# Layer norms move from VectorE to ScalarE, a product of the first feed-forward layer is shared with GpSimd, and eight PSUM banks are dealt out anew

## The diff under test

In the first layer the four layer norms are applied by ScalarE, as scale and bias of an activation, in place of VectorE; GpSimd works out the bias with two more small operations, and the input's norm is done a batch earlier. The score banks go from four to two, the banks for transposed probabilities from one to two, the banks for granules from two to three, and each granule gets a new bank. ScalarE copies z ahead of the transposed probabilities. In f0u every third hidden tile is scaled out of PSUM by ScalarE and multiplied by GpSimd, the absolute maximum takes three hidden tiles in one reduce, and the loops are unrolled. In f0d the residual is added one batch later. In f1c ScalarE rounds tile m+1 after the high part of tile m, not before it.

```diff
@@ -159,13 +159,13 @@
-    SC = 4
-    granules = [(0, "H2", -2, 0), (1, "H3", -2, 1), (2, "CT", 1, 0), (3, "Y", -2, 1), (4, "XT", 1, 0), (5, "Y", -2, 1),
-                (6, "O", -1, 0), (8, "K", 1, 1), (9, "Q", 1, 0), (10, "V", 1, 1), (12, "X5", -1, 0), (14, "H0", -1, 0),
-                (15, "H1", -1, 1)]
-    LN_X, LN_O, LN_Y, LN_OUT = (1, 2), (7, 8), (6, 10), (13, 14)
-    MUL_G1, ADD_BE1, ADD_XN, MUL_G2, ADD_BE2, ADD_B2 = 8, 9, 10, 11, 12, 13
+    SC = 2
+
+    granules = [(0, "H2", -2, 0), (1, "H3", -2, 1), (2, "CT", 1, 2), (3, "Y", -2, 0), (4, "XT", 1, 1), (5, "Y", -2, 0),
+                (6, "O", -1, 2), (8, "K", 1, 0), (9, "Q", 1, 1), (10, "V", 1, 2), (12, "X5", -1, 0), (14, "H0", -1, 1),
+                (15, "H1", -1, 2)]
+    LN_X, LN_O, LN_Y, LN_OUT = (12, 13, 13), (7, 8, 8), (6, 7, 7), (13, 14, 14)
+    MUL_G2, MUL_G1, ADD_BE1, ADD_XN, ADD_BE2, ADD_B2, MAXIMUM = 8, 9, 10, 11, 12, 15, 15
...
         ps_scores = [t.ps(f"ps_scores{i}", [P, TT, S]) for i in range(SC)]
-        ps_pT = t.ps("ps_pT", [P, TT, TT, P])
+        ps_pT = [t.ps(f"ps_pT{i}", [P, TT, TT, P]) for i in range(2)]
         ps_z = t.ps("ps_z", [P, 512])
-        ps_misc = [t.ps(f"ps_misc{i}", [P, 512]) for i in range(2)]
+        ps_misc = [t.ps(f"ps_misc{i}", [P, 512]) for i in range(3)]
 
...
-                    pe.wait_ge(done[users[j]], b.at(off - back)(1, 1))
+                    if users[j] == "O":
+                        pe.wait_ge(x5_normal, b.at(off - back)(TT, TT))
+                    else:
+                        pe.wait_ge(done[users[j]], b.at(off - back)(1, 1))
...
+                            pe.wait_ge(pT_done, b.at()(STEPS, s - 4))
+                                    last = nc.tensor.transpose(ps_pT[r % 2][:, kt, qt, :],
...
+                def normalize(b, off, n, dst, src, ready):
+                    act.wait_ge(shift_done[n], b.at(off)(1, 1))
+                    for tt in range(TT):
+                        nc.scalar.activation(dst[:, tt, :], src[:, tt, :], ACT.Identity, bias=shift[:, n, tt:tt + 1],
+                                             scale=rstd[:, n, tt:tt + 1]).then_inc(ready, 1)
+
+                def background(b, s):
+                    if s == LN_Y[2] and b.on(-2):
+                        normalize(b, -2, 2, y, y, y_normal)
+                    if s == LN_O[2] and b.on(-1):
+
+                        act.wait_ge(full["X5"], b.at(-1)(1, 0))
+                        act.wait_ge(x5_b2_done, b.at(-1)(1, 0))
+                        normalize(b, -1, 1, x5, ps_misc[bank_of["O"]][:, :].rearrange("p (t d) -> p t d", d=D), x5_normal)
+                    if s == LN_X[2] and b.on(2):
+
+                        act.wait_ge(full["XT"], b.at(-1)(1, 1))
+                        act.wait_ge(x5_done, b.at(-1)(1, 1))
+                        normalize(b, 2, 0, xn[:, b.batch(2) % 3], x[:, b.par(2)], xn_done)
+                    if s == LN_OUT[2] and b.on(-2):
+                        par = b.par(-2)
+                        act.wait_ge(xn_stored[par], b.alternate(-2)(0))
+                        act.wait_ge(absmax_step, b.at(-4)(2, 1))
+                        normalize(b, -2, 3, xn_new[:, par], x_new[:, par], xn_new_normal)
...
+                        exists, r = step(b, s - 6)
+                        if exists and r % HPT == HPT - 1:
+                            z, off = r // HPT, -1 if s < 6 else 0
+                            act.wait_ge(z_full, b.at(off)(ZT, z + 1))
+                            if z == 0:
+
+                                act.wait_ge(full["O"], b.at(off)(1, 0))
+                            nc.scalar.copy(zT[0][:, z, :], ps_z[:, 0:S]).then_inc(z_hi_done, 1)
...
-                            nc.scalar.copy(pT[:, z % ZB, :, place, :], ps_pT[:].rearrange("p k q c -> p k (q c)")).then_inc(pT_done, 1)
-                        exists, r = step(b, s - 6)
-                        if exists and r % HPT == HPT - 1:
-                            z, off = r // HPT, -1 if s < 6 else 0
-                            act.wait_ge(z_full, b.at(off)(ZT, z + 1))
-                            if z == 0:
-
-                                act.wait_ge(full["O"], b.at(off)(1, 0))
-                            nc.scalar.copy(zT[0][:, z, :], ps_z[:, 0:S]).then_inc(z_hi_done, 1)
+                            nc.scalar.copy(pT[:, z % ZB, :, place, :], ps_pT[r % 2][:].rearrange("p k q c -> p k (q c)")).then_inc(pT_done, 1)
...
+                        background(b, s)
...
-                def normalize(b, off, n, dst, src, ready):
-
-                    dve.wait_ge(rstd_done[n], b.at(off)(1, 1))
-                    for tt in range(TT):
-                        nc.vector.tensor_scalar(dst[:, tt, :], src[:, tt, :], mean_var[:, n, tt, 0:1],
-                                                rstd[:, n, tt:tt + 1], ALU.subtract, ALU.mult).then_inc(ready, 1)
-                    dve.wait_ge(ready, b.at(off)(TT, TT))
...
-                    if s == LN_Y[1] and b.on(-2):
-                        normalize(b, -2, 2, y, y, y_normal)
...
-                    if s == LN_O[1] and b.on(-1):
-
-                        dve.wait_ge(full["X5"], b.at(-1)(1, 0))
-                        dve.wait_ge(x5_b2_done, b.at(-1)(1, 0))
-                        normalize(b, -1, 1, x5, ps_misc[bank_of["O"]][:, :].rearrange("p (t d) -> p t d", d=D), x5_normal)
-                        dve.sem_inc(done["O"], 1)
-                    if s == LN_X[0] and b.on(1):
-                        dve.wait_ge(x_loaded[b.par(1)], b.alternate(1)(16))
-                        statistics(b, 1, 0, x[:, b.par(1)])
-                    if s == LN_X[1] and b.on(1):
-
-                        dve.wait_ge(full["XT"], b.at(-1)(1, 0))
-                        dve.wait_ge(x5_done, b.at(-1)(1, 0))
-                        normalize(b, 1, 0, xn[:, b.batch(1) % 3], x[:, b.par(1)], xn_done)
+                    if s == LN_X[0] and b.on(2):
+                        dve.wait_ge(x_loaded[b.par(2)], b.alternate(2)(16))
+                        statistics(b, 2, 0, x[:, b.par(2)])
...
-                    if s == LN_OUT[1] and b.on(-2):
+                    if s == MAXIMUM and b.on(-2):
                         par, at = b.par(-2), b.at(-2)
-                        dve.wait_ge(xn_stored[par], b.alternate(-2)(0))
-                        normalize(b, -2, 3, xn_new[:, par], x_new[:, par], xn_new_normal)
-                        dve.sem_inc(xn_new_done, 1)
+                        dve.wait_ge(xn_new_normal, at(TT, TT))
                         nc.vector.tensor_reduce(tile_max[:], flat(xn_new[:, par]), axis=AX.X, op=ALU.max,
...
+                nc.gpsimd.memset(zeros[:], 0.0).then_inc(zeroed, 1)
+                pool.wait_ge(zeroed, 2)
+
                 def inverse_deviation(b, off, n):
                     pool.wait_ge(mean_var_done[n], b.at(off)(TT, TT))
                     nc.gpsimd.tensor_tensor(var_eps[:, n, :], mean_var[:, n, :, 1], eps_tile[:], ALU.add).then_inc(var_eps_done[n], 1)
                     pool.wait_ge(var_eps_done[n], b.at(off)(1, 1))
                     nc.gpsimd.tensor_tensor(rstd[:, n, :], var_eps[:, n, :], minus_half[:], ALU.pow).then_inc(rstd_done[n], 1)
+                    pool.wait_ge(rstd_done[n], b.at(off)(1, 1))
+                    nc.gpsimd.tensor_tensor(mean_rstd[:, n, :], mean_var[:, n, :, 0], rstd[:, n, :], ALU.mult).then_inc(mean_rstd_done[n], 1)
+                    pool.wait_ge(mean_rstd_done[n], b.at(off)(1, 1))
+                    nc.gpsimd.tensor_tensor(shift[:, n, :], zeros[:], mean_rstd[:, n, :], ALU.subtract).then_inc(shift_done[n], 1)
 
                 def body(b):
                     row = lambda n: rows[n][:].unsqueeze(1).broadcast_to([P, TT, D])
...
-                                dve.wait_ge(up_full, at(IT, j + 1))
-                                dve.wait_ge(silu_done, at(IT, j + 1))
-                                nc.vector.scalar_tensor_tensor(h[:, j, tok], ps_u[j % 3][:], out_scale["up"][:, j:j + 1],
-                                                               silu[:, j % 2, :], ALU.mult, ALU.mult).then_inc(h_done, 1)
-                                if j:
-                                    tile_maximum(b, j - 1)
...
+                        for j in range(IT):
+                            k = IT * n + j
+                            act.wait_ge(gate_full, k + 1)
+                            if k >= SR:
+                                act.wait_ge(h_dve_done, dve_tiles(k - SR))
+                                if pool_tiles(k - SR):
+                                    act.wait_ge(h_pool_done, pool_tiles(k - SR))
+                            nc.scalar.activation(silu[:, k % SR, :], ps_g[j % 3][:], ACT.Silu, bias=0.0,
+                                                 scale=out_scale["gate"][:, j:j + 1]).then_inc(silu_done, 1)
+                            if by_pool(k):
+                                act.wait_ge(up_full, k + 1)
+                                nc.scalar.activation(h[:, j, tok(n)], ps_u[j % 3][:], ACT.Copy, bias=0.0,
```

(122 more changed lines are left out.)

181 lines of the change are left out of this document (63 added, 118 removed).

## What the kernel has to compute

```python
x = x + tanh(g_xattn[0]) * L0_xattn(layernorm(x), ctx, ctx, mask, ...)
x = x + tanh(g_ffn[0]) * L0_ffn(layernorm(x), ...)
x = x + tanh(g_xattn[1]) * L1_xattn(layernorm(x), ctx, ctx, ...)
x = x + tanh(g_ffn[1]) * L1_ffn(layernorm(x), ...)

def L0_xattn(q, k, v, ...):            # 16 heads of 16
    p = softmax((q @ Wq)(k @ Wk)^T / sqrt(16) + mask)
    z = (p @ (v @ Wv)) @ Wd
    x = layernorm(z) * g1 + be1 + q
    return layernorm(relu(x @ W1 + b1) @ W2 + b2 + x) * g2 + be2

def L0_ffn(x, ...):                    # fq: to 8 bits and back, one scale from max|x| of the whole tensor
    xq = fq(x)
    h = fq(silu(xq @ fq_w(w_gate).T) * (xq @ fq_w(w_up).T))
    return h @ fq_w(w_down).T

def L1_ffn(x, ...):                    # its last stage
    return qdq16(o) @ dequant(w_down).T
```

## The kernel as it stood

| | before |
|---|---|
| time, median of 3 | 4301.66 us (4290.87 to 4302.56) |
| the profiled execution, its own time | 4297.95 us |
| span of its trace | 4296.2 us |
| busy over the whole span | PE 85%, DVE 64%, ACT 60%, POOL 35% |
| first layer, 1500 us from 200 to 1700 | PE 1239.88 us busy, DVE 1028.13, ACT 898.51, POOL 804.52; mean granted clock 0.92 |
| wide attention, 1600 us from 2200 to 3800 | PE 1479.47 us busy; mean granted clock 0.97 |
| f1c, mean of one 128x768 operation | ACT round 936 ns, ACT high part 817 ns, DVE low part 957 ns |
| matmuls of 256 columns in one granule at 1000 us | start about 0.12 us apart |

### One profiled run, no edit

One profiled execution on the slowest core, in us unless ns is written; L12 is line 12 of the kernel. 1 busy time (PEld: TensorE's weight loads), 2 busy tenths in 40 slices (PEclk: granted clock), 3 DMA queues, 4 the chain that ended last, 5 costly groups with the idle time before them and its releaser, 6 DMA issues. The chain is left out here.

```text
span 4296.2 us, 89341 instructions
## 1 busy us (share of the span) xinstructions
PE 3651.6 (85%) x30924; PEld 3110.9 (72%) x30924; DVE 2763.7 (64%) x7058; ACT 2594.0 (60%) x6648; POOL 1493.2 (35%) x1622
## 2 busy tenths in 40 slices
PE   5988888888888873755999999999999985977988
PEld 4777777777777761334888888888888875977978
DVE  4676777767776755784555555565555545678854
ACT  4666666666666643553666666666666652477765
POOL 3555555555555540001333333333333330000000
PEclk8999999999999986897999999999999996999999
DMA  2010001000010001141000100010001003432333
GB/s 68 16 36 26 26 26 38 26 26 26 28 36 26 21 21 64 39 153 66 26 26 31 33 26 26 27 37 26 26 26 35 24 17 131 156 104 86 121 101 96
DMA packets 178704, 209.23 MB, mean 49 GB/s; under 512 B 13153, under 2 KB 151137, under 8 KB 178274
## 3 DMA queue, kind: packets, MB, share of 16 engines
q1 hardware_dynamic: 178274, 203.68, 14.7%
HBM read 133.37 MB, written 70.25 MB: 47 GB/s over the span
## 5 line engine op out<-in xcount | busy, mean ns | idle before, releaser
L1096 POOL TENSOR_TENSOR a_probs<-a_exps,a_inv_sums 128x512 f32<-128x512 f32 x512 | 535.4, 1046 | 802.9 <-DVE a_inv_sums L1069 798.4
L661 POOL TENSOR_TENSOR a_probs<-a_exps,a_inv_sums 128x512 f32<-128x512 f32 x512 | 538.5, 1052 | 568.6 <-DVE a_inv_sums L634 567.7
L506 ACT ACTIVATE a_exps<-a_scores_masked,a_minus_max 128x256 f32<-128x256 f32 x1024 | 514.5, 506 | 297.1 <-DVE a_minus_max L615 296.0
L974 ACT ACTIVATE a_exps<-a_ps_scores,a_minus_max 128x256 f32<-128x256 f32 x1024 | 480.1, 479 | 182.2 <-DVE a_minus_max L1052 182.2
L615 DVE CUSTOM_DVE_ANT_0 a_scores_masked<-a_ps_scores,a_minus_mask 128x256 f32<-128x256 f32 x1024 | 390.9, 419 | 151.2 <-PE a_ps_scores L406 125.4
L960 ACT COPY a_pT<-a_ps_pT 128x512 f32<-128x512 f32 x512 | 301.8, 589 | 291.5 <-PE a_ps_pT L915 287.0
L492 ACT COPY a_pT<-a_ps_pT 128x512 f32<-128x512 f32 x512 | 296.9, 580 | 243.7 <-PE a_ps_pT L441 243.4
L441 PE MATMUL a_ps_pT<-c_ident,a_probs 128*128 128x128 f32 x2048 | 341.5, 291 | 111.9 <-POOL a_probs L661 68.5
L441 PEld LDWEIGHTS a_ps_pT<-c_ident,a_probs 128*128 128x128 f32 x2048 | 230.7, 146 | 197.2 <-POOL a_probs L661 110.0
L915 PE MATMUL a_ps_pT<-c_ident,a_probs 128*128 128x128 f32 x2048 | 323.1, 280 | 34.5 <-ACT a_pT L960 34.4
L1052 DVE TENSOR_REDUCE a_minus_max<-a_ps_scores 128x2 f32<-128x512 f32 x512 | 344.2, 676 | 4.3 <-PE a_ps_scores L880 3.0
(11 more groups left out here) (328 smaller groups left out, 12406.2 us busy)
## 6 DMA issues: line engine op xcount, KB each, us to landing
a_ctx<-in_ctx SPq DMA_DIRECT2D x64, 256.0 KB, 3.2
x<-a_x_new SPq DMA_DIRECT2D x64, 256.0 KB, 2.1
xn<-a_xn_new SPq DMA_DIRECT2D x64, 256.0 KB, 2.2
f1u_xT_hi<-xT_dram SPq DMA_DIRECT2D x64, 256.0 KB, 2.6
f1u_xT_lo<-xT_dram SPq DMA_DIRECT2D x64, 256.0 KB, 2.9
a_x<-in_x SPq DMA_DIRECT2D x32, 256.0 KB, 3.8
a_x_res<-in_x SPq DMA_DIRECT2D x32, 256.0 KB, 3.0
f0u_xn<-xn SPq DMA_DIRECT2D x16, 512.0 KB, 3.7
```

The source lines that it names most:

```text
L506: nc.scalar.activation(exps[:, s % EB, qt, :], scores_masked[:, s % MB, qt, :], ACT.Exp, bias=minus_max[:, s % SB, qt:qt + 1], scale=-1.0, ...
L661: nc.gpsimd.tensor_tensor(probs[:, r % PB], exps[:, r % EB], inv_sums[:, r % SB, :].unsqueeze(2).broadcast_to([P, TT, S]), ALU.mult).then_ ...
L974: nc.scalar.activation(exps[:, s % EB, qt, :], ps_scores[s % SC][:, qt, :], ACT.Exp, bias=minus_max[:, s % SB, qt:qt + 1], scale=1.0, accu ...
L1096: nc.gpsimd.tensor_tensor(probs[:, r % PB], exps[:, r % EB], inv_sums[:, r % SB, :].unsqueeze(2).broadcast_to([P, TT, S]), ALU.mult).then_ ...
```

## Expected

The prediction took TensorE to bound the first layer, VectorE f0u and f0d, and a three-operation ring f1c; 85 + 30 + 4 + 36 = 155 us off 4302 gave 4146 us, 8 in 10 between 4070 and 4225.

## Timing with the edit

The kernel now needs 4.4% less time.

The changed kernel takes 4104.98 us (median of 4, 4098.97 to 4110.6), beside 4296.26 us for the kernel before in the same comparison: a ratio of 0.9558, 95% interval 0.9539 to 0.9577. That is 191 us off, against 155 forecast.

What follows compares the result with a forecast made beforehand.

Steps and rivals of the forecast that it cites:

- What sets the pace of the first layer: First layer: TensorE sets the pace, busy 1240 of 1500 us at clock 0.92; the rest are short waits.
- Three waits go because of the new banks, 85 us: First layer: TensorE's waits for H0's low part, ScalarE's copy and O's norm go, 122 us in 1400; 85 us taken.
- the other two waits: First layer: TensorE's waits for ScalarE's copy of transposed probabilities (35.4 us) and for O's norm (29.0 us) should go.
- Two score banks make TensorE wait for the maxima: First layer, counter-case: ScalarE's added work delays VectorE's maxima; 0.7 us on 256 pairs, 4325 us; slower given 0.03.
- The moved norms are a cost on ScalarE, not a gain: First layer: ScalarE, busy 60%, gets eight more activations a batch, some 4 us of 50.
- f0u, 30 us: f0u: VectorE sets the pace; fewer products and maxima shorten a chunk from 10 us, 30 us over 16 chunks.
- The 7.8 us: f0u: VectorE's forecast time per chunk, with four products and two maxima over three tiles.
- f1c, 36 us: f1c: rounding overlaps the low part, breaking a 2710 ns ring; TensorE takes over at 2.15 us a tile, 36 us.
- f0d, 4 us: f0d: bounded by VectorE's own work, which stays; a gain of 4 us.

## Review

### Why the prediction held in its number and missed in its main cause

**What sets the pace of the first layer.** The prediction said TensorE and its short waits. That is so: of the 3.7 us that a batch became shorter, fewer waits of TensorE give 1.3 and its faster clock 2.4.

**Three waits go because of the new banks, 85 us.** This is the step that failed: it let three kinds of TensorE's waits go because each part of the work had another PSUM bank, and took the first layer's gain from that. The size was near (112.2 us), the cause was not; that the time fell into the range is in part luck. The main cause of the measured outcome is in the list of slots, the fixed order of each engine's work in a batch. The maximum of the output's norm on VectorE and the addition of the bias b2 on GpSimd went from slots 14 and 13 to slot 15: the maximum behind the low part of H0, the addition behind the last products of the softmax. With these two moved alone in the old first layer it ended 68.5 us earlier. With all banks as before and the norms on VectorE, but the whole new list, the kernel took 4130.8 us, and some 87 of the 112 us were there. With the new banks, the new list and the norms on VectorE it took 4100.1 us; with the two entries then put back at their old slots, 4204.6, and only 13 of the 112 us were left, new banks and all.

The rows named the wait truly: H2, a part of the feed-forward block that shared a PSUM bank with H0, waited 50.3 us in 1200 for H0's low part. The prediction took the shared bank for the reason, where the low part was late. With H0 and H2 on one bank again and all else as changed, the kernel took 4112.4 us and the wait was 0.2 us. With the two entries at their old slots and the norms on VectorE the new banks did take the wait away (30.8 us with the old banks), but the time moved by only 5 us, which the intervals do not separate: a late VectorE then held up TensorE at the score banks (142.7 us in 1200).

The banks are worth what the other two waits are. The second bank for transposed probabilities is worth 40 us by the times and 36 by the ratios (4144.7 without it), and the third granule bank 14 or 11, too near to the noise to be sure (4119.2). Both together with the old score banks are worth 75 (4179.5 with all banks as before), and with the norms on VectorE 31. The prediction said that the next user of O's bank now comes two steps later; before it was Q in slot 9, now it is V in slot 10, which is one. The wait is gone from the rows all the same.

Three things stay open. The two entries were not put back with the norms on ScalarE, as the changed kernel has them; what is shown with the norms on VectorE is taken over to it, as it takes the same time (intervals 0.9527 to 0.9563 and 0.9539 to 0.9577). With the entries put back, b2's addition also ran beside the input's norm on VectorE and slowed it (942 ns instead of 408), a pair that neither the kernel before nor the changed one has, so a part of the 104 us between 4100.1 and 4204.6 may not hold for the changed kernel. And the two were not moved one without the other, so how the effect divides between them is not known.

**The clock.** The sum had no term for it, and it is the larger half. Before, two waits of 1.83 and 2.11 us fell within five microseconds, and behind them the granted clock went from 1.00 to 0.50. From 200 to 1400 us there is one such stretch in each of 25 batches, some five microseconds long in the mean; the mean clock is 0.95, where after it is 1.00. Mean clocks between the two levels are mixtures of them: around this stall the windows of 2 us show 1.00 ahead of it and 0.50 behind it, and 0.66 and 0.63 only where the clock changes. The Trainium skill, "TensorE: Matmul & The Clock Gate", Part 1, names these two levels of the gate, 1.2 GHz and 2.4 GHz. The trace agrees as to one being half of the other. A mean of 0.95 over 1200 us is 60 us of work lost, about as much as the largest kind of wait in that window (54.6 us).

**Two score banks make TensorE wait for the maxima.** This was named as the way to the other side, at 0.7 us a pair. The wait came, 55.2 us in 1200, about 0.25 us on each of some 220 pairs: at 56 places VectorE was behind, at the others not. With the new banks, the norms on VectorE and the two entries put back it was 142.7 us. So the way is real, but what opened it was VectorE's own work and not, as the sentence had it, ScalarE's.

**The moved norms are a cost on ScalarE, not a gain.** Right with the old banks, where they cost 49 us (4130.8 with the norms on VectorE, 4179.5 on ScalarE). With the new banks the difference can't be measured (4100.1 and 4105.0).

**f0u, 30 us.** The mechanism was right (VectorE sets the pace, and gets less work), the size was not: 53.1 us. The sum does not follow from its own terms either, as 10 less 7.8 us over 16 chunks are 35 us. Before, a chunk took 10.4 us, not 10 (96 products start from 1683.7 to 1847.7 us, six a chunk), and after it takes 6.8, not 7.8 (from 1570.6 to 1677.8 us, 15.7 chunks). The groups by line of this stage after:

```profile
L1353 ACT ACTIVATE f0u_silu<-f0u_ps_g,f_out_scale_gate 128x512 f32<-128x512 f32 x96 | 65.2, 704 | 5.4 <-PE f0u_ps_g L1324 5.4
...
L1379 DVE TENSOR_REDUCE f0u_tile_max<-f_h 128x1 f32<-128x1536 f32 x32 | 55.7, 1744 | 0.0
L1403 DVE SCALAR_TENSOR_TENSOR f_h<-f0u_ps_u,f_out_scale_up,f0u_silu 128x512 f32<-128x512 f32 x64 | 45.1, 745 | 6.8 <-PE f0u_ps_u L1324 3.9 <-ACT f0u_silu L1353 2.9
```

One maximum over three tiles takes 1744 ns where three took 3 x 676 = 2028, and VectorE's idle time before the products fell from 30.5 us over the whole stage to 6.8. VectorE is busy 106 of the 112 us from 1568 to 1680, and ScalarE 105. The 7.8 us took three single maxima for one over three tiles, 0.6 us a chunk too much, and added durations as if every operation stood alone: 64 products of 745 ns are 47.7 us, and VectorE was busy with them for 45.1.

**f1c, 36 us.** 29.6 us came, with the mechanism as said: a tile's rounding, high part and low part ran one behind the other in a ring, and now the rounding of the next tile overlaps the low part. The three groups after:

```profile
L1943 DVE TENSOR_TENSOR f1c_o_lo<-f1c_o,f1c_o_hi 128x768 fp32r<-128x768 int16 x64 | 61.2, 958 | 29.8 <-ACT f1c_o_hi L1921 29.8
L1912 ACT ACTIVATE f1c_o<-f_big,c_scales 128x768 int16<-128x768 f32 x64 | 59.6, 932 | 6.3 <-DVE c_scales L1937 6.0 <-DVE f1c_o_lo L1943 0.4
L1921 ACT CAST f1c_o_hi<-f1c_o 128x768 fp32r<-128x768 int16 x64 | 53.3, 834 | 37.5 <-PE f1c_ps L73 37.5
```

VectorE's wait for the high part fell from 84.0 to 29.8 us, ScalarE's rounding no longer waits for VectorE (63.6 to 0.4), and the high part waits for TensorE instead, 37.5 us: the ring is broken and TensorE sets the pace, busy 109.9 of the 110 us from 3985 to 4095. Tiles were 2.71 us apart before (4114.8 to 4285.3 us, 63 steps) and are 2.26 now (3951.8 to 4094.2). Both means hold the start of the stage, where TensorE waits 14.5 us for its weights in either kernel and begins at half clock (matmuls 0.21 us apart, later 0.12). Behind it tiles were 2.68 us apart and are 2.20. The prediction's step was 2.71 to 2.15, 0.56 us a tile where 0.48 came.

**f0d, 4 us.** Nothing came: the stage's 32 roundings of h start over 71.2 us before (1856.4 to 1927.6) and 70.7 after (1691.1 to 1761.8). From the start of f0d to the start of f1c the time is the same within 2.3 us.

### What to carry to other kernels

When a row says that A waits for B in a bank, ask what B's engine did just before: a buffer more takes only the wait away that it names, and a late engine finds the next shared thing. In a pipeline of fixed slots, put work that nobody waits for (a running maximum, an addition needed half a batch later) behind what TensorE waits for at that place. And read the granted clock beside the waits: behind two waits of 2 us close together came some five microseconds at half clock in each batch, and getting rid of them brought more (2.4 us a batch) than the smaller sum of waits (1.3 us).

### What the runs showed of the hardware

The same normalization of the output, 128x256 on VectorE, took 401 ns at the least and 1127 in the median before. With only the maximum and b2's addition moved to slot 15 in the old first layer its median was 410. In the timeline of before, two of them take 2.32 us from 1033.66 on while GpSimd's addition and product run from 1033.52 to 1035.84. The input's norm shows it too: with the new list and the norms on VectorE one took 408 ns in the median from 200 to 1400 us, and 942 with b2's addition put beside it. The product of x_new, with two inputs in SBUF, took 1414 ns in the median before and 744 after; it stayed at 1415 with the two entries moved alone, so its change belongs to the rest of the new list. The Trainium skill, "SBUF — State Buffer", section "SBUF: two separate sides", says that VectorE and GpSimd share one pair of ports, that a VectorE operation in a two-port mode or with two inputs in SBUF needs it, and that whichever starts first holds it for its whole instruction. These durations agree with it, but no run here changed that overlap and nothing else.

The granted clock does not follow from the total of the waits, nor from the longest. TensorE waited 158 us in 1200 before, with a mean clock of 0.95, and 160 us with one bank for transposed probabilities in the changed kernel, with 1.00. With all banks as before and the norms on ScalarE it waited 139 us, 1.5 at the longest, and the clock was 0.96; with the norms on VectorE and the new banks it waited 137 us, 2.2 at the longest, and the clock was 0.99. The waits view does not show it; the clock has to be read beside it.
